# Moving a quarter of the u*B product of a state-space scan to GpSimd, and the relu of the step sizes to VectorE

### Which function is being tuned?

```python
dt, Bm, Cm = ...                       # 16 columns each of dbc, for every token
delta = softplus(dt @ dt_proj_w.T + dt_proj_b)
A = -exp(A_log)                        # 512 inner channels x 16 states
dA = exp(einsum('bld,dn->bldn', delta, A))
dBx = (delta * xs)[..., None] * Bm[:, :, None, :]
def step(h, inp):                      # over the 1354 tokens
    dA_t, dBx_t, C_t = inp
    h = dA_t * h + dBx_t
    y = einsum('bdn,bn->bd', h, C_t)
    return (h, y)
```

### Which lines change?

The u*B product of block 3 goes to GpSimd, which does it for the next step between its two products with C; VectorE's instruction keeps blocks 0 to 2. GpSimd reads the B row from SBUF, where ScalarE copies it right behind the first decay of a step. The relu of the step sizes goes from ScalarE to VectorE, and u = delta*xs of blocks 0 to 2 from VectorE to GpSimd. VectorE's product now waits for the copy of the B row too, and its last scan of a step for GpSimd's product.

```diff
--- before.py
+++ after.py
@@ -337,6 +337,7 @@
         free = wparts[:, :, :, :, :].rearrange("p s w q n -> p (s w q n)").bitcast(F32)
         u = free[:, 0:DB * MN].rearrange("p (d n) -> p d n", d=DB)
         Cs = [free[:, DB * MN + i * MW:DB * MN + (i + 1) * MW] for i in range(4)]
+        Bs = [free[:, DB * MN + i * MW:DB * MN + (i + 1) * MW] for i in range(4, 6)]
 
         xnf = xn[:, :, :].rearrange("p t n -> p (t n)")
         zg = [xnf[:, 0:MN], xnf[:, MN:2 * MN], xT3[:, 0, 0:MN], xT3[:, 1, 0:MN]]
@@ -425,6 +426,9 @@
         m_delta = sem("m_delta")
         m_u = sem("m_u")
         m_b = sem("m_b")
+        m_bs = sem("m_bs")
+        m_dbp = sem("m_dbp")
+        m_abs = sem("m_abs")
         m_c = sem("m_c")
         m_cs = sem("m_cs")
         m_dA = sem("m_dA")
@@ -625,12 +629,29 @@
             for dst, key in ((mwin, "mwin"), (mwx, "mwx"), (mwdt, "mwdt"), (mwo, "mwo")):
                 pool.dma_start(dst, a[key]).then_inc(mw_in, DMA)
 
+            for d in range(DB - 1):
+                pool.wait_ge(m_delta, d + 1)
+                nc.gpsimd.tensor_tensor(u[:, d, :], delta[:, d, :], xs[:, d, :], ALU.mult).then_inc(m_u, 1)
+
+            def last_times_b(k):
+
+                c, n = divmod(k, DS)
+                pool.wait_ge(m_bs, k + 1)
+                if c and n == 2:
+                    pool.wait_ge(m_y, c)
+                nc.gpsimd.tensor_tensor(dBx[k % 2][:, DB - 1, :], u[:, DB - 1, c * MW:(c + 1) * MW], Bs[k % 2], ALU.mult)\
+                    .then_inc(m_dbp, 1)
+
+            pool.wait_ge(m_u, DB)
+            last_times_b(0)
             for k in range(NC * DS):
 
                 pool.wait_ge(m_cs, k + 1)
                 if k >= 2:
                     pool.wait_ge(m_acc, k - 1)
                 for h in range(2):
+                    if h and k + 1 < NC * DS:
+                        last_times_b(k + 1)
                     b = slice(2 * h, 2 * h + 2)
                     pool.wait_ge(m_h, DB * k + 2 * h + 2)
                     nc.gpsimd.tensor_tensor(hC[k % 2][:, b, :], hS[k % 2][:, b, :],
@@ -933,6 +954,7 @@
                 c, n = divmod(k, DS)
                 if k:
                     pe.wait_ge(m_db, k)
+                    pe.wait_ge(m_bs, k)
                 nc.tensor.matmul(psB[:, 0:MW], ident[0:48, DR + n:DR + n + 1].broadcast_to([48, P]),
                                  dbc[:, c * MW:(c + 1) * MW], start=True, stop=True).then_inc(m_b, 1)
                 if k:
@@ -1241,10 +1263,9 @@
                 for c in range(NC):
                     n = slice(c * MW, (c + 1) * MW)
                     act.wait_ge(h_done, i + 1)
-                    last = nc.scalar.activation(delta[:, d, n], psH[i % H_BANKS][:, 0:MW], ACT.Abs, bias=mdb[:, d:d + 1])
-                    nc.scalar.activation(u[:, d, n], psH[i % H_BANKS][:, 0:MW], ACT.Relu, bias=mdb[:, d:d + 1]).then_inc(h_used, 1)
+                    nc.scalar.activation(delta[:, d, n], psH[i % H_BANKS][:, 0:MW], ACT.Abs, bias=mdb[:, d:d + 1]).then_inc(m_abs, 1)
                     i += 1
-                own(last)
+                act.wait_ge(m_abs, (d + 1) * NC)
                 own(nc.scalar.activation(delta[:, d, :], delta[:, d, :], ACT.Exp, scale=-1.0))
                 for j in range(len(QUADS)):
                     m = len(QUADS) * d + j
@@ -1268,6 +1289,14 @@
                 act.wait_ge(m_h, DB * (k + 1))
                 nc.scalar.activation(carry[:, n * DB:(n + 1) * DB], hS[k % 2][:, :, MW - 1], ACT.Copy).then_inc(m_carry, 1)
 
+            def copy_b(k):
+
+                act.wait_ge(m_b, k + 1)
+                if k >= 2:
+                    act.wait_ge(m_dbp, k - 1)
+                nc.scalar.activation(Bs[k % 2], psB[:, 0:MW], ACT.Copy).then_inc(m_bs, 1)
+
+            copy_b(0)
             act.wait_ge(m_delta, DB)
             for k in range(NC * DS):
                 act.wait_ge(m_c, k + 1)
@@ -1275,6 +1304,8 @@
                     act.wait_ge(m_hc, 2 * (k - 3))
                 nc.scalar.activation(Cs[k % 4], psC[:, 0:MW], ACT.Copy).then_inc(m_cs, 1)
                 decay(k, 0)
+                if k + 1 < NC * DS:
+                    copy_b(k + 1)
                 decay(k, 1)
                 if k:
                     keep(k - 1)
@@ -1817,6 +1848,10 @@
 
             for d in range(DB):
 
+                for c in range(NC):
+                    i = H0["mamba_dt"] + d * NC + c
+                    dve.wait_ge(m_abs, d * NC + c + 1)
+                    ts(u[:, d, c * MW:(c + 1) * MW], psH[i % H_BANKS][:, 0:MW], mdb[:, d:d + 1], 0.0, ALU.add, ALU.max).then_inc(h_used, 1)
                 for j, (_, c_) in enumerate(QUADS):
                     m = len(QUADS) * d + j
                     dve.wait_ge(sq_ready, m + 1)
@@ -1824,14 +1859,16 @@
                     dve.wait_ge(m_poly, m + 1)
                 tt(delta[:, d, :], prod, u[:, d, :], ALU.add).then_inc(m_delta, 1)
                 dve.wait_ge(m_delta, d + 1)
-                tt(u[:, d, :], delta[:, d, :], xs[:, d, :], ALU.mult).then_inc(m_u, 1)
+            tt(u[:, DB - 1, :], delta[:, DB - 1, :], xs[:, DB - 1, :], ALU.mult).then_inc(m_u, 1)
 
             def times_b(k):
+
+                dve.wait_ge(m_bs, k + 1)
                 c = k // DS
                 dve.wait_ge(m_b, k + 1)
                 if k == 0:
                     dve.wait_ge(m_u, DB)
-                tt(dBx[k % 2], u[:, :, c * MW:(c + 1) * MW], wide(psB[:, 0:MW], DB, MW), ALU.mult).then_inc(m_db, 1)
+                tt(dBx[k % 2][:, 0:DB - 1, :], u[:, 0:DB - 1, c * MW:(c + 1) * MW], wide(psB[:, 0:MW], DB - 1, MW), ALU.mult).then_inc(m_db, 1)
 
             def scan(k, d):
                 n, s = k % DS, DB * k + d
@@ -1865,6 +1902,7 @@
                 if k + 1 < NC * DS:
                     times_b(k + 1)
                 scan(k, 2)
+                dve.wait_ge(m_dbp, k + 1)
                 scan(k, 3)
             finish(NC - 1)
             first_weights_lo("f2", 0)
```

### What does the profiler show before the change?

How to read it: one execution, slowest core, us unless ns; L and a number is a source line. 1 busy time by engine, 2 the same in 40 slices (tenths; PEclk the granted TensorE clock), 3 DMA queues, 4 the chain that set the end, 5 groups by cost and what they waited for, 6 DMA issues and landing times.

```text
span 1807.9 us, 22612 instructions
## 1 busy us (share of the span) xinstructions
PE 1448.8 (80%) x8406; PEld 1055.8 (58%) x8406; DVE 1313.9 (73%) x1881; ACT 796.7 (44%) x1355; POOL 626.5 (35%) x390
## 2 busy tenths in 40 slices
PE   2692688398899999889956878788797998399993
PEld 2582576285778885667422333233566777388883
DVE  6656678867478885676669999999554647578884
ACT  1001667005377776231485545545252112188771
POOL 8003564100267762000004656656000000247762
PEclk7595899698999999999967989999899999599997
DMA  5003576302367773001000000000220000368873
GB/s 219 1 24 91 169 219 205 108 24 62 97 216 261 251 240 125 29 25 39 0 0 0 0 1 0 1 1 0 108 86 18 1 0 23 123 202 260 258 247 118
DMA packets 72729, 174.05 MB, mean 96 GB/s; under 512 B 16898, under 2 KB 38524, under 8 KB 72108
## 3 DMA queue, kind: packets, MB, share of 16 engines
q1 hardware_dynamic: 60716, 132.24, 22.8%
q0 software_dynamic: 11904, 40.37, 6.4%
HBM read 152.71 MB, written 19.87 MB: 95 GB/s over the span
## 4 chain that ended last, share of the span: by engine, by line
PE 50%; DVE 29%; issue 7%; ACT 6%; DMA 5%; POOL 1%; SPq 0%; ACTq 0%; DVEq 0%; POOLq 0%
PE psY L822 13%; DVE work L1839 10%; PE psY L744 10%; PE psH L728 10%; PE psH L771 4%; PE psY L786 3%; PE psY L834 3%; DMA wparts<-in_w 2%; DVE work L1834 2%; DVE x L1540 2%; DVE xn L1350 1%; PE psH L899 1%; PE psM L683 1%; ACT xn L1102 1%; PE psH L908 1%
## 5 line engine op out<-in xcount | busy, mean ns | idle before, releaser
L636 POOL TENSOR_TENSOR work<-work,wparts 128x904 f32<-128x904 f32 x96 | 201.6, 2101 | 237.5 <-DVE work L1839 232.9
L728 PE MATMUL psH<-V,wparts 128*128 128x256 f16 x2160 | 251.7, 276 | 20.1 <-DVE wparts L1380 12.1
L744 PE MATMUL psY<-wparts,work 128*128 128x256 f16 x2160 | 246.3, 274 | 18.9 <-DVE wparts L1380 18.5
L728 PEld LDWEIGHTS psH<-V,wparts 128*128 128x128 f16 x2160 | 211.0, 98 | 53.7 <-DVE wparts L1380 13.9
L744 PEld LDWEIGHTS psY<-wparts,work 128*128 128x128 f16 x2160 | 210.8, 98 | 48.4 <-DVE wparts L1380 23.3
L956 PE MATMUL psH<-work,ident 128*128 128x452 f32 x384 | 176.1, 587 | 45.7 <-POOL work L636 31.6
L1839 DVE TENSOR_TENSOR_SCAN work<-psM,carry,work 128x452 f32<-128x452 f32 x192 | 206.3, 1134 | 0.0
L1262 ACT ACTIVATE psM<-adjT,mA 128x452 f32<-128x452 f32 x192 | 123.1, 642 | 152.9 <-DVE work L1839 152.9
L1500 DVE SCALAR_TENSOR_TENSOR work<-xn,work 128x512 f16<-128x512 f32 x180 | 131.6, 759 | 67.5 <-ACT work L1080 67.2
L571 POOL DMA_INDIRECT V<-xd_f,gi x40 | 51.8, 1295 | 340.3 <-DVEq L1485 329.2
L956 PEld LDWEIGHTS psH<-work,ident 128*128 128x128 f32 x384 | 68.7, 197 | 150.1 <-issue 71.5
(11 more groups left out here) (283 smaller groups left out, 2440.6 us busy)
## 6 DMA issues: line engine op xcount, KB each, us to landing
stage<-in_w SPq DMA_DIRECT2D x102, 512.0 KB, 5.1
xT<-in_w SPq DMA_DIRECT2D x36, 512.0 KB, 6.8
adjT<-in_w SPq DMA_DIRECT2D x36, 512.0 KB, 6.5
wparts<-in_w SPq DMA_DIRECT2D x18, 512.0 KB, 6.3
adjT<-in_adj SPq DMA_DIRECT2D x11, 677.0 KB, 17.1
adjT<-in_adj POOLq DMA_DIRECT2D x1, 7447.0 KB, 22.1
tmp<-in_b SPq DMA_DIRECT2D x30, 128.0 KB
b<-in_b SPq DMA_DIRECT2D x28, 128.0 KB, 5.0
```

Of the source, the lines that this page charges most:

```text
L636: nc.gpsimd.tensor_tensor(hC[k % 2][:, b, :], hS[k % 2][:, b, :], Cs[k % 4].rearrange("p (o n) -> p o n", o=1).broadcast_to([P, 2, MW]), A ...
L728: last = nc.tensor.matmul(psH[i % H_BANKS][:, f % 2 * BLK:(f % 2 + 1) * BLK], wp[fb][:, ws, 0, wq, (kk * fb + f) * P:(kk * fb + f + 1) * P ...
L744: last = nc.tensor.matmul(psY[y % Y_BANKS][:, 0:D], hB[fb][s][hq][:, f, h * P:(h + 1) * P], wp[fb][:, ws, 1, wq, f * D:(f + 1) * D], start ...
```

### How fast was the old version?

| what | value |
|---|---|
| median of 3 runs | 1812.18 us |
| the profiled execution: its own time, its span | 1809.96 us, 1807.9 us |
| VectorE busy, share of the span | 1313.9 us, 73% |
| GpSimd busy | 626.5 us, 35% |
| ScalarE busy | 796.7 us, 44% |
| 965 to 1270 us, busy: VectorE, PE, GpSimd, ScalarE | 299.57, 255.99, 200.67, 148.77 of 305 us |

### Did it help?

About level: a run takes 0.4% less time than it did.

The kernel takes 1804.34 us (median of 7 runs, 1799.1 to 1807.0) against 1811.73 us of the kernel before (7 runs, 1807.89 to 1815.2). The ratio is 0.996, with a 95% interval of 0.9943 to 0.9976: 7.4 us faster, where 23 us were forecast. The profiled execution took 1803.25 us, with a span of 1801.5 us.

The account below looks back on a forecast made before the run. VectorE was taken to bound the scan stage; 22 us saved over 47 scan steps and 1 us ahead of the scans gave 1812.2 - 22 - 1 = 1789 us, with a range of 1784 to 1800 us.

Parts of the forecast that it names:

- The part on the middle of a chunk: Scan step: VectorE sets it, 452 fewer product columns save about 0.47 us, so a step takes 5.68 us, not 6.15.
- Two terms of the sum: Whole kernel: 22 us saved over the scan steps and about 1 us in the stretch ahead of the scans.
- 0.2 us to spare: ScalarE in a scan step: with the copy first, the second decay ends at 4.5 us, its scan starts at 4.7.
- the gain by 47 steps: Scan stage: about 0.47 us saved in each of 47 steps, 22 us in all.
- strongest way to the other side: Scan steps: late B row and copy delay every second decay by 0.53 us; step 6.21 us, kernel about 1815 us.
- 1 us was to be won: Ahead of the scans: ScalarE loses three relus, VectorE takes them and gives up 1.57 us of u; gain about 1 us.
- the limit there at 9.9 us a block: Ahead of the scans: VectorE, with the relus added and u given up, becomes the limit at about 9.9 us a block.
- half of the wide one: GpSimd in a scan step: its third product is half as wide as one of its other two, about 1.1 us.

### Why was the prediction wrong?

It forecast 1789 us, 23 us faster; the kernel became 7.4 us faster, 1804.3 us. The part on the middle of a chunk held. VectorE set the scan step, its product over 1356 columns in place of 1808 took 1538 ns in place of 2010, and a step in the middle of a chunk went from 6.15 to 5.68 us. Two terms of the sum were off.

**The main cause: the copy of the B row was weighed in a middle step only.** The forecast set out that the copy, ahead of the second decay on ScalarE, leaves 0.2 us to spare, and multiplied the gain by 47 steps. It named the late row as its strongest way to the other side, but as the copy's own 0.53 us in every step. In the trace VectorE's scan waits at four places, and each time for longer than the copy takes: 1.9 and 1.8 us in the first steps, 2.9 and 3.1 us at the two chunk ends, 9.7 us in all. At the second chunk's end TensorE stood still for 6.75 us while VectorE emptied the sums, then ran eight matmuls in 5.70 us at a granted clock of 0.57, and only then spread the row. ScalarE works in order: waiting to copy the row, it kept back a decay that needed nothing of it, and VectorE's scan waited. So the scan stage gained 13.9 us and not 22. The account closes by the traces: VectorE's products took 22.7 us less in all (73.8 in place of 96.5), the scans waited 9.7 us more, and the products waited about 1 us less.

With nothing but the copy put behind the second decay the idle time ahead of the scans fell from 9.7 to 0, the scan stage got another 5.2 us shorter (19.1 us against the kernel before), and the kernel took 1794.4 us. What is left of the gap is the product's own wait for the row and its copy, 4.5 us where the kernel before had waited 1.1 us for the row. With one row spread ahead of the sums at each chunk's start the wait moved one step on and grew (13.7 us in all, kernel 1803.6 us): the sums in front of the row are what makes it late.

How late depends on TensorE's clock. Over the idle stretch ahead of the eight matmuls the mean granted clock was 0.62, over the matmuls themselves 0.57, and behind them 1.00, where eight took 3.30 us. The slow matmuls agree with the Trainium skill, "TensorE: Matmul & The Clock Gate", section "What's actually happening", by which TensorE runs at 1.2 GHz after it has been idle. The trace shows it behind the idle 6.75 us. By an estimate from the waits at the chunk ends (2.92 us behind matmuls of 5.53 us, 3.09 us behind 5.70 us) all but some 0.7 us of each is owed to the lower clock; no run tested this by itself. In the first step TensorE, idle for 18 us before, spread the B row in 1.84 us, at a granted clock of 0.50, where it takes 1.02 us in the middle of a chunk.

**The stretch ahead of the scans lost 2.8 us where 1 us was to be won.** The forecast had VectorE as the limit there at 9.9 us a block. It took 11.0 us (934.20 to 945.20 us, from one block's first factor to the next). The term that was missing is contention: GpSimd's product u = delta*xs of 3.06 us ran beside VectorE's first factor of the next block, which has two SBUF inputs, and that took 2.74 us in place of 1.57, three times, 3.5 us in all. With GpSimd's product left out the factor took 1.56 us, a block 9.8 us and the stretch 45.7 us, 0.7 us less than before the change: without the contention the forecast of 1 us nearly held. With relu and u back where they were it took 46.5 us.

This is what the Trainium skill, "SBUF — State Buffer", section "SBUF: two separate sides", states: VectorE and GpSimd share a port pair under an exclusive lock, and a VectorE operation with two SBUF inputs waits for a GpSimd operation reading SBUF that came first. The trace agrees: the usual 1.57 us of the factor began where the GpSimd product ended, to 0.15 us. In the scan steps nothing of the kind is seen. Scan and product have one of their two wide inputs in PSUM; four scans took 4.30 us at a chunk's end of the kernel before, where GpSimd was idle beside the first two, and 4.30 us in the middle of a chunk after the change, where GpSimd is idle for only 0.28 us of a step.

**The two together account for the scan stage and the stretch ahead of it.** They gained 11.1 us by the traces (13.9 - 2.8). With both costs taken out, the copy late and relu and u back, the two stretches gained 19.9 us and the kernel took 1790.5 us, 20.5 us less than the kernel before in the same measurement, where 23 us were forecast.

**What stays open.** Between the 11.1 us of the two stretches and the 7.4 us of the medians lie 3.7 us. The stages before, whose code is the same, ended 5.0 us later in the profiled execution. The unchanged kernel, traced twice, had its first step size at 913.1 and 910.7 us, six changed kernels at 914.3 to 918.2 us, and single runs of the unchanged kernel lie between 1804 and 1816.5 us. Whether the change shifts the stages before by some microseconds or the traces fell that way isn't settled. Nor is it why the medians fell by more than the changed stretch when the copy was put late (10.0 us for 5.2) or GpSimd's product u was left out (6.2 us for 3.5).

### What carries over to other kernels?

A gain per step times the number of steps holds for the middle of a loop. Look at its first steps and at each place where a stage is emptied, with the new wait in the order of its engine: there an operand can come microseconds late, and an engine that works in order then keeps back everything behind the wait, so put a copy for later use behind the work that the next instruction of the limiting engine needs. When work goes from VectorE to GpSimd, see which VectorE instructions will run beside it: those with two SBUF inputs paid for the overlap here, those with an input in PSUM did not. And where a stage leaves TensorE idle, price its next matmuls at the lower clock: here they stood just ahead of the row that the next step asked for.

### What did the runs show of the hardware?

- GpSimd and VectorE together: VectorE's product of two SBUF inputs over 1356 columns took 2.74 us beside a GpSimd product that had started 1.7 us before it, and 1.56 to 1.57 us alone. The whole 2.74 us count as busy in the profile, so the stall shows as a long instruction and not as idle time. The three relus from PSUM took 1.88 us in the same moment, and 1.88 us with GpSimd's product left out.
- A GpSimd float32 product took 1142 ns for 452 columns, 2100 ns for 904 and 3058 ns for 1356, about 2.1 ns a column on top of some 0.18 us. The forecast, half of the wide one, had 1.1 us and was close.
- Eight matmuls of 452 columns took 4.7 to 6.4 us behind idle stretches of 6.75 to 7.1 us, and 3.3 us at the full clock. In the kernel before this cost VectorE 1.1 us at one chunk's end (6.36 us for the eight) and next to nothing at the other (5.38 us); 5.5 and 5.7 us became waits of 2.9 and 3.1 us once ScalarE had to copy the row ahead of a decay.
